# Transposing every second dense block on VectorE instead of TensorE, with a ring of 10

**Profiler page.** One profiled execution on the slowest core, in us unless ns is written; L12 is line 12 of the kernel. 1 busy time (PEld: TensorE's weight loads), 2 busy tenths in 40 slices (PEclk: granted clock), 3 DMA queues, 4 the chain that ended last, 5 costly groups with the idle time before them and its releaser, 6 DMA issues.

```text
span 1689.4 us, 23909 instructions
## 1 busy us (share of the span) xinstructions
PE 1481.2 (88%) x7712; PEld 1184.3 (70%) x7712; DVE 990.1 (59%) x3157; ACT 890.1 (53%) x1856; POOL 628.7 (37%) x669
## 2 busy tenths in 40 slices
PE   2999989989998998899899989997988899998992
PEld 1777667766776776677667767775777787787882
DVE  6554455555556555555565555556666656666772
ACT  0266555535555555455555545554454666665773
POOL 7175422333332333333313333314334444345212
PEclk7899999999999999999999999998999999999996
DMA  3076544555554555455545555555666788788773
GB/s 131 5 275 219 207 168 165 190 172 179 189 191 145 196 190 190 160 192 195 191 146 192 193 181 171 192 182 185 228 234 233 261 315 311 275 320 300 273 265 123
DMA packets 83144, 343.41 MB, mean 203 GB/s; under 512 B 15969, under 2 KB 19768, under 8 KB 57932
## 3 DMA queue, kind: packets, MB, share of 16 engines
q1 hardware_dynamic: 49324, 247.87, 40.2%
q0 software_dynamic: 33696, 94.01, 17.0%
HBM read 195.17 MB, written 149.68 MB: 204 GB/s over the span
## 4 chain that ended last, share of the span: by engine, by line
PE 58%; ACT 16%; DVE 10%; DMA 9%; issue 5%; SPq 0%; POOL 0%; ACTq 0%; POOLq 0%; DVEq 0%
PE bank L559 24%; PE bank L604 10%; ACT xs L702 8%; PE bank L549 6%; PE bank L582 6%; PE bank L605 5%; DMA out<-xs 4%; DMA xs<-in_x 4%; ACT XD L747 4%; PE bank L575 4%; DVE stats L899 2%; DVE xs L894 2%; ACT xdT L712 2%; DVE prod L922 1%; ACT xT L688 1%
## 5 line engine op out<-in xcount | busy, mean ns | idle before, releaser
L559 PE MATMUL bank<-Md,xT 128*128 128x256 f32 x3136 | 766.2, 389 | 19.5 <-ACT xT L688 19.0
L559 PEld LDWEIGHTS bank<-Md,xT 128*128 128x128 f32 x3136 | 580.5, 195 | 89.8 <-ACT xT L688 24.3
L894 DVE SCALAR_TENSOR_TENSOR xs<-bank,xs 128x512 f32<-128x512 f32 x392 | 270.6, 690 | 404.2 <-PE bank L559 404.0
L688 ACT ACTIVATE xT<-bank 128x512 f32<-128x512 f32 x392 | 230.0, 587 | 336.4 <-PE bank L549 336.4
L702 ACT ACTIVATE xs<-xs,nmr,rstd 128x256 f32<-128x256 f32 x784 | 404.5, 590 | 1.3 <-DVE nmr L916 1.3
L473 POOL DMA_INDIRECT XD<-in_x,dst_idx x196 | 186.7, 952 | 559.9 <-DMA outc<-XD 511.8
L899 DVE BATCH_NORM_STATS2 stats<-xs 128x6 f32<-128x256 f32 x784 | 281.9, 401 | 0.0
L549 PE MATMUL bank<-ident,xs 128*128 128x128 f32 x1568 | 245.3, 280 | 28.6 <-DMA xs<-in_x 22.2
L549 PEld LDWEIGHTS bank<-ident,xs 128*128 128x128 f32 x1568 | 191.2, 143 | 102.4 <-issue 45.0
L466 POOL DMA_INDIRECT XS<-in_x,src_idx x196 | 185.7, 948 | 132.2 <-issue 57.2
L604 PE MATMUL bank<-Mh,xdT 128*128 128x256 f32 x784 | 207.5, 388 | 0.4 <-DVE agg L1006 0.4
(11 more groups left out here) (169 smaller groups left out, 1155.7 us busy)
## 6 DMA issues: line engine op xcount, KB each, us to landing
xs<-in_x SPq DMA_DIRECT2D x98, 1024.0 KB, 5.4
out<-xs SPq DMA_DIRECT2D x98, 1024.0 KB, 8.7
outc<-XD SPq DMA_DIRECT2D x38, 512.0 KB, 2.9
XS<-outc POOLq DMA_DIRECT2D x38, 512.0 KB, 6.1
BC<-tab SPq DMA_DIRECT2D x98, 128.0 KB
Ac<-tab SPq DMA_DIRECT2D x49, 128.0 KB
XS<-in_x,src_idx POOLq DMA_INDIRECT x196
XD<-in_x,dst_idx POOLq DMA_INDIRECT x196, 4.5
```

What stands on the lines that cost most here:

```text
L559: mm = pe.matmul(ps[Y_BANK[y % 2]][:, u * D:(u + 1) * D], xT[n % XT][:, u, h, :], Md[:, h, :], start=h == 0, stop=h == HALVES - 1)
L688: act.activation(xT[n % XT][:, :, :, :].rearrange("p u h n -> p (u h n)"), ps[XT_BANK[n % 2]][:, :], ACT.Copy).then_inc(xt_sb, 1)
L894: dve.scalar_tensor_tensor(pair, ps[Y_BANK[y % 2]][:, :], ETA * LAM, pair, ALU.max, ALU.add).then_inc(h_done, 1)
```

**Timings so far.**

| what | value |
|---|---|
| time, median of 3 | 1693.36 us |
| profiled execution: time, span | 1691.19 us, 1689.4 us |
| busy share PE, VectorE, ScalarE | 88%, 59%, 53% |
| granted TensorE clock, mean of the span | 0.964 |
| 420 to 1100 us (rounds): PE busy, DMA share | 616.51 of 680 us, 0.53 |
| 1300 to 1660 us (tail): PE busy, DMA share | 333.66 of 360 us, 0.77 |
| spill of 512 KB, issue to landing, median | 2.9 us |
| statistics of 128x256 on VectorE, mean of one | 401 ns |
| DMA packets in all, under 512 B | 83144, 15969 |

**Computes.**

```
ZU = einsum('nd,kdr->knr', Z, U)                       # 4 heads, rank 16
logits = (ZU[:, src] * ZU[:, dst]).sum(-1) / 4
alpha = softmax of logits over the edges of each dst
agg = segment_sum(alpha * ZU[:, src], dst)
ssa = einsum('k,knr,kdr->nd', softmax(head_w), agg, U)
Z_half = 0.5 * Z + 0.5 * ssa
residual = Z_half - (Z_half @ Dmat.T) @ Dmat
out = layernorm(Z + relu(Z_half + 0.5 * residual @ Dmat - 0.05))
```

**Patch.** Blocks with an odd number are loaded a second time, by 16 transfers each: quarters of the rows by quarters of the columns, so that a partition holds runs of 64 columns. VectorE transposes two pieces per step in 32x32 blocks straight into `xT`, and the gradient uses a copy of the matrix with its rows reordered (`MdX`). TensorE's transposes and ScalarE's copies are left out for these blocks. The ring of chunks goes from 11 to 10 and `LAG` from 9 to 8, and item T moves from the start of a round to its end. Index scratch moves to another buffer, and TensorE waits for the reordered matrix.

```diff
-RING = 11
-LAG = 9
+RING = 10
+LAG = 8
@@ schedule
         if i % GC == 0 and i // GC < GROUPS:
             order.append(("N", i // GC))
-        if 0 <= p + 1 < CHUNKS:
-            order.append(("T", p + 1))
         m()
         e(0); m(); d(); q(0); m(); e(1); m(); e(2); m(); d(); q(1); m(); e(3); m(); e(4); m(2)
         q(2); d(); m(); e(5); m(); q(3); d(); m(); e(6); m(); q(4); m(9); q(5)
+        if 0 <= p + 1 < CHUNKS:
+            order.append(("T", p + 1))
@@
+def by_quarters(n):
+    b, m = divmod(n, STEPS)
+    return b % 2 == 1
+def t_number(n):
+    b, m = divmod(n, STEPS)
+    return b // 2 * STEPS + m
@@
+        xq = sb("xq", [P, 4, BT, F])
+        MdX = sb("MdX", [P, HALVES, D])
@@ SyncE
+            def load_quarters(b):
+                free(sp, xq_sb, BT * (b // 2))
+                rows = x[block_base(b):block_base(b) + BN, :]
+                for u in range(4):
+                    for q in range(4):
+                        v = rows[q * 2 * P:(q + 1) * 2 * P, u * F:(u + 1) * F].rearrange("(j t) c -> j t c", t=BT)
+                        sp.dma_start(xq[u * 32:(u + 1) * 32, q, :, :], v).then_inc(xq_in, 16)
...
+            load_quarters(1)
...
                     if m == 0 and XSLOTS <= b + 1 < NBLOCKS:
                         load_x(b + 1)
+                    if m == 1 and b % 2 == 0 and 0 < b < NBLOCKS:
+                        load_quarters(b + 1)
@@ TensorE, x_gradient
-                pe.wait_ge(xt_sb, n + 1)
+                quarters = by_quarters(n)
+                if quarters:
+                    pe.wait_ge(xq_sb, 2 * t_number(n) + 2)
+                else:
+                    pe.wait_ge(xt_sb, t_number(n) + 1)
...
-                        mm = pe.matmul(ps[Y_BANK[y % 2]][:, u * D:(u + 1) * D], xT[n % XT][:, u, h, :], Md[:, h, :],
+                        mm = pe.matmul(ps[Y_BANK[y % 2]][:, u * D:(u + 1) * D], xT[n % XT][:, u, h, :], (MdX if quarters else Md)[:, h, :],
@@ TensorE (x_transposes) and ScalarE (copy_x), in ORDER
-                    if b < NBLOCKS:
+                    if b < NBLOCKS and not by_quarters(b * STEPS):
@@ VectorE
+            for u in range(4):
+                for h in range(HALVES):
+                    at = (2 * u + h) * 32
+                    dve.tensor_copy(MdX[u * 32:(u + 1) * 32, h, :], Md[at % P:at % P + 32, at // P, :]).then_inc(w_dve, 1)
+            def transpose_quarters(n):
+                b, m = divmod(n, STEPS)
+                if m == 0:
+                    dve.wait_ge(x_in[b % XSLOTS], 16 * (b // XSLOTS + 1))
+                    dve.wait_ge(xq_in, 256 * (b // 2 + 1))
+                if n >= XT:
+                    dve.wait_ge(y_ps, Y["D", n - XT] + 1)
+                for u in range(2):
+                    dve.transpose(xT[n % XT][:, u, :, :].rearrange("p h (q j) -> p h q j", q=4),
+                                  xq[:, :, 2 * m + u, :].rearrange("p q (h i) -> p h q i", h=HALVES)).then_inc(xq_sb, 1)
@@ VectorE, in ORDER
                     if m == 3 and 0 <= b - 1 < NBLOCKS:
                         scales(b - 1)
+                    if n + 1 < NSTEPS and by_quarters(n + 1):
+                        transpose_quarters(n + 1)
                     if 0 <= n < NSTEPS:
                         residual(n)
```

More of the change, by code:

```diff
@@ L215, in build @@
         xt_flat = xdT[:, :, :, :].rearrange("p r h n -> p (r h n)")
+        xs_flat = XS[:, :, :, :].rearrange("p s t d -> p (s t d)")
         zst_flat = Zst[:, :, :].rearrange("p r n -> p (r n)")
@@ L238, in build @@
         srow = part(zst_flat, 3904, 2 * P).rearrange("p (a w) -> p a w", a=2)
[L239 to L250, removed]
+        iota_i = part(xs_flat, 0, WINC, i32)
+        iota_w = part(xs_flat, 256, WINC)
+        iota_g = part(xs_flat, 512, TILES + 2)
+        rank_i = part(xs_flat, 720, P, i32)
+        padn = part(xs_flat, 848, P)
+        rank0 = part(xs_flat, 976, PIECES + 1, i32)[:Q, :]
+        at_i = part(xs_flat, 988, PIECES, i32)[:Q, :]
+        row_i = part(xs_flat, 996, PIECES, i32)[:Q, :]
+        row_f = part(xs_flat, 1004, PIECES)[:Q, :]
+        count = part(xs_flat, 1012, PIECES)[:Q, :]
+        stop = part(xs_flat, 1020, PIECES)[:Q, :]
+        base = part(xs_flat, 1028, PIECES)[:Q, :]
         const_step = sem("const_step")
@@ L273, in build @@
         xt_sb = sem("xt_sb")
+        xq_in = sem("xq_in")
+        xq_sb = sem("xq_sb")
         y_ps = sem("y_ps")
@@ L538, in _ @@
                 mm.then_inc(w_pe, 1)
-            pe.wait_ge(w_dve, 16)
+            pe.wait_ge(w_dve, 24)
             def x_transposes(b, m):
@@ L544, in x_transposes @@
                     pe.wait_ge(x_in[b % XSLOTS], 16 * (b // XSLOTS + 1))
-                free(pe, xt_sb, n - 1)
+                k = t_number(n)
+                free(pe, xt_sb, k - 1)
                 for u in range(2):
@@ L548, in x_transposes @@
                         c = u * HALVES + h
-                        tr = pe.transpose(ps[XT_BANK[n % 2]][:, c * P:(c + 1) * P],
+                        tr = pe.transpose(ps[XT_BANK[k % 2]][:, c * P:(c + 1) * P],
                                           xs[b % XSLOTS][:, 2 * m + u, h * P:(h + 1) * P], ident[:, :])
@@ L684, in copy_x @@
             def copy_x(n):
-                act.wait_ge(xt_ps, n + 1)
+                k = t_number(n)
+                act.wait_ge(xt_ps, k + 1)
                 if n >= XT:
                     act.wait_ge(y_ps, Y["D", n - XT] + 1)
-                act.activation(xT[n % XT][:, :, :, :].rearrange("p u h n -> p (u h n)"), ps[XT_BANK[n % 2]][:, :], ACT.Copy
+                act.activation(xT[n % XT][:, :, :, :].rearrange("p u h n -> p (u h n)"), ps[XT_BANK[k % 2]][:, :], ACT.Copy
                                ).then_inc(xt_sb, 1)
@@ L844, in _ @@
                 dve.tensor_tensor(Md[:, a, :], Mh[:, a, :], ps[4 + a][:, 0:D], ALU.add).then_inc(w_dve, 1)
+            dve.wait_ge(w_dve, 16)
             wide = [Q, PIECES, WINC]
```

**Effect.** Slower: a run takes 36.2% more time than it did.

The changed kernel takes 2306.26 us (median of four runs, 2295.95 to 2313.7), against 1691.46 us before on the same chips: 1.3624 times as long, 95% interval 1.3579 to 1.3669. The forecast was 1831 us with a range up to 1930.

What follows compares the result with a forecast made beforehand. The prediction took TensorE to bound the edge rounds, busy 617 of 680 us. It summed 1693 + 75 (rounds: 147 lost, 72 won) + 63 (tail: 108 less 45) to about 1831 us, range 1730 to 1930.

Steps and rivals of the forecast that it cites:

- 3.0 us per chunk for the late tables: Edge rounds: table loads issued directly before their round, behind the spill, cost 3.0 us x 49 chunks = 147 us.
- The landing: Edge rounds: tables issued until 906.79 land in a time like the spill's 2.9 us, at about 909.5.
- The idle time: Edge rounds: some of the 4 us delay is idle time TensorE has anyway, so 3.0 us per chunk count.
- 72 us won by fewer transposes in the rounds: Edge rounds: TensorE saves 57 rounds x 2 steps x 0.63 us = 72 us; VectorE's transposes should largely hide.
- the tail: Dense tail: sixteen quarter loads ahead of a store cost 6 us x 18 pairs = 108 us, less 45: net +63 us.
- Table loads and quarters as rivals: Rounds, in the follow-ups' forecasts: they grew because tables are asked for late, or because 784 quarter loads delay them; no chances given.
- The way to the faster side: Whole kernel: tables in time, quarters in unused DMA time; half to two thirds of 123 us kept, about 1625 us; faster 0.10.

**Why the direction was right and the size wrong.**

**The main cause.** Most of the 615 us that the kernel lost (1691 to 2306 us) came from the place of the table loads in SyncE's order, not from the transposes. A round is four dense steps and the edge work of one chunk of 512 edges. The tables are what the softmax over seven chunks leaves in HBM; three loads bring one chunk's part back before VectorE can aggregate it and TensorE can multiply the result (the edge gradient). With the smaller ring the change asked for them directly before the round that uses them, no longer a round ahead, and behind the spill, a store that waits for ScalarE's last work in the round before. That move alone, made in the kernel before, took it from 1692 to 2111 us; in the changed kernel, asking for 42 of the 49 tables a round earlier took 338 us off, from 2306 to 1968.

**The step that failed: 3.0 us per chunk for the late tables.** The prediction named this mechanism and its order in the queue rightly. It priced it at a delay of 4 us per chunk, 2.9 of them for the landing of the loads, less about 1 us of idle time that TensorE had anyway: 3.0 us x 49 = 147 us. With the move alone the 48 rounds from the first aggregation to the last grew from 1051.5 to 1484.3 us: 9.0 us each, three times the price. Two terms were wrong, and one was nearly right.

- The landing, mis-sized by 3.8 us. 2.9 us was taken over from the spill, a store of 512 KB. The tables are three loads of 128 KB. In the rounds shown the aggregation started 6.4 to 7.1 us after the last issue (7.1 with the move alone; 6.7 and 6.4 in two rounds of the changed kernel), whether or not the quarter loads (the second load of every other block, in 16 transfers) were there. The landings recorded in the traces have a median of 6.7 us over the 49 chunks with the move alone, and 6.7 us already in the kernel before. So the right price lay in the trace from which the forecast was made, though the page prints no landing for these loads; for another load of 128 KB, a half of `Dmat` at the start, the list of DMA issues gave 5.9 us. While the tables alone were under way, the DMA share was 0.28 with 88 GB/s, against 0.90 with 303 GB/s under the spill just before; at 88 GB/s their 384 KB take 4.5 us, an estimate. The Trainium skill, "DMA: Bandwidth & Descriptors", section "Rules for kernel authors", says that a transfer whose outermost dimension is smaller than 16, a broadcast for instance, runs on at most that many DMA engines; here that dimension of the source is the 4 heads. The traces agree: a share of 0.28, and 0.25 in the kernel before, is about 4 of the 16 engines. By that page's 27 GiB/s for one engine (section "Specifications") an estimate is 1.1 us for each of the three, 3.4 us in all, less than the 4.5 us at the measured rate. No run loads the tables in another shape, so it is argued and not shown that the four engines are the reason.
- The clock, which the sum put at nothing: 1.5 us. Between 420 and 1100 us the granted clock was 0.98 before; between 420 and 1600 us it was 0.87 with the move alone and 0.86 in the changed kernel. In one round of the changed kernel four matmuls took 2.07 us right after a wait of 7.97 us, at a granted clock of 0.50, the level of 1.2 GHz; 9 us later four of the same line took 1.03 us at 1.00, that of 2.4 GHz. For the same work TensorE was busy 616.51 / 680 x 21.9 = 19.9 us a round before and 817.16 / 1180 x 30.9 = 21.4 with the move alone.
- The idle time, nearly right. With the landing as measured, the forecast's delay of 4 us becomes about 8. TensorE's idle time went from 21.9 - 19.9 = 2.0 us a round to 30.9 - 21.4 = 9.5, so 7.5 us of it showed and half a microsecond was absorbed, not 1. Most of it is the wait for the aggregation: 317 us in all, 6.6 a round, where there had been 0.4 us in all. The dense steps behind the edge gradient stand in the same fixed order, so TensorE did not fill the wait with them.

The idle time and the clock together are the 9.0 us: 7.5 + 1.5. (The forecast also wrote 909.5 for 906.79 + 2.9, which is 909.7; that changes little.)

**72 us won by fewer transposes in the rounds (two steps a round, 0.63 us each): hardly any of it came.** The matmul time did go (transposes 245 to 124 us), and VectorE's two transposes cost 0.83 us a step as forecast. But with 42 tables early and the second load in one transfer (a variant that leaves out the splitting into column quarters) the rounds took 1106 us, against 1126 with the same ring and no second load: 20 us, no more than runs of one kernel differ. With the quarter loads as they are they took 1168, so 42 us were lost. What held the rounds instead no run isolates. One sign is that ScalarE waited 254 us for VectorE's statistics of the edge rows in that variant and 170 us without the second load: VectorE's transposes may not hide as the forecast assumed.

**Second, the tail: named, and half its size.** The forecast charged 6 us per pair of blocks for issuing sixteen quarter loads ahead of a store and for their bytes: +63 us in the tail after what the transposes give back. Measured were +135 (388.6 to 524.0 us). An issue of a quarter load took 0.61 us and not 0.33, so that SyncE stood 10.5 to 12 us over 16 of them before it could issue the store. TensorE waited 131 us in the tail, up to 11.4 at a time, for transposes that waited for quarters, and its granted clock there fell from 0.98 to 0.84, which the sum had no term for either. The runs part the loss, all with early tables, from 400 us with no second load: 457 us with one transfer of the same bytes in 8 KB runs, 495 with 16 transfers in 2 KB runs, 536 with 16 in 256-byte runs. So about 57 us go to loading the bytes twice and transposing them on VectorE, 38 to sixteen transfers in place of one (with shorter runs, which this step does not part from the number), and 41 to runs of 256 bytes in place of 2 KB. TensorE's waits for these transposes in the tail go the same way: 42, 87 and 133 us. The Trainium skill's "DMA: Bandwidth & Descriptors", section "Specifications", gives 512 bytes as the least transfer for full rate. The runs lie on either side of that and do not show the limit itself: an issue took 608 against 422 ns, and 16 x 0.186 us x 18 pairs of blocks = 54 us of issuing would already cover the 41.

**Table loads and quarters as rivals.** The quarter loads are not what makes the tables late: the wait for tables was 381 us without any of them and 422 us with them, and with 42 tables early it was 73 us with or without them.

**The way to the faster side** asked for tables that land in time and quarters in unused DMA time. With the first granted in 42 of 49 rounds, and the second load in one transfer, the kernel still took 1814 us, 122 more than before: the second condition was not met.

**What to carry to other kernels.**

A smaller ring can move a prefetch: follow every load whose place in the issue order changes, and ask what its queue waits for just ahead of it; here one item's place ahead of a wait or behind it was worth 370 us in a kernel of 1700. Price a late load by the landing time of that very transfer, not of another (here 6.7 us and not 2.9), and add what TensorE's clock does in the gap. A load that is cut into many transfers costs its issuing queue time as well: count the issues ahead of what must not wait.

**What the runs showed of the hardware.**

- A 128x256 float32 transpose in 32x32 blocks on VectorE took 416 ns (mean of 392), about as much as a statistics instruction of that size (401 ns).
- Three loads of 128 KB, each with its 4 heads outermost in the source, kept 0.25 to 0.28 of the 16 DMA engines busy while they were alone under way, and landed 6.7 us after the last issue (median of 49), where a store of 512 KB took 2.9 us.
- SyncE took 422 ns to issue a 64 KB transfer in 2 KB runs and 608 ns in 256-byte runs (medians of 784); a block's store took 0.33 us in the kernel before.
- TensorE was busy longer with fewer instructions: 6928 in 1551 us against 7712 in 1481 us, at a mean granted clock of 0.848 against 0.964.
